# Reordering the head and the tail of the expert layer in a two-layer attention and mixture-of-experts kernel

## The chip, the cores and the metric

The kernel runs on one core of a Trainium2 chip. The metric is the time of one execution on the device in microseconds. Its engines are TensorE (PE), VectorE (DVE), ScalarE (ACT), GpSimd (POOL) and SyncE (SP), each with a queue of its own that is worked off in the order written; they meet through semaphores.

## The reference

Two blocks of cross attention, each with a feed-forward layer behind it, over x of shape (2, 512, 128). Only the last layer is touched by the change; it is a mixture of 8 experts with the two best per token:

```python
def _L1_ffn_ref(x, w_gate, W1, b1, W2, b2):
    flat_x = x.reshape(-1, D)
    gate = jax.nn.softmax(flat_x @ w_gate.T, axis=-1)
    topk_scores, topk_idx = jax.lax.top_k(gate, TOP_K)
    cw = (jax.nn.one_hot(topk_idx, N_EXPERTS) * topk_scores[..., None]).sum(axis=1)
    h = jax.nn.gelu(jnp.einsum('td,edh->teh', flat_x, W1) + b1, approximate=False)
    y = jnp.einsum('teh,ehd->ted', h, W2) + b2
    out = jnp.einsum('ted,te->td', y, cw)
...
x = x + _L1_ffn_ref(_layernorm(x, axis=-1), ...)
```

## The kernel before, in words

The 1024 tokens lie as [128 partitions, 2 batch rows, 4 tiles, 128]. The earlier layers end with x in SBUF, each token's mean and inverse deviation beside it, and a copy of these rows in DRAM (table). The last layer computes only the chosen experts: the 2048 pairs of token and expert are sorted by expert and each expert's list is filled up to a multiple of 128. This gives at most 23 slots (SLOTS) of 128 rows, and each slot has one expert.

A slot n passes through these steps; each helper is one entry in the queue of its engine:
- GpSimd gathers the slot's 128 rows from table by an indirect DMA into xg (L379). It issues 12 gathers ahead (AHEAD), and from the 13th on alternates one gather with one scatter of a finished slot (L388, into returned), for the first 19 slots (BY_DMA).
- VectorE normalizes the rows: normalize_slots (L1246).
- TensorE turns them: turn_slots (L563), after it has read the slot's expert into a register (L822). VectorE brings the result from PSUM to SBUF: take_xgT (L1253). Before the product VectorE also copies the expert's first weight into a fixed place: stage_w1 (L1241), whose register read is L1238.
- TensorE: product1 (4 matmuls, recorded as 8 passes); ScalarE: four GELUs (L547); TensorE: product2.
- VectorE multiplies by the gate weight of each row and leaves y_out: take_y (L1259).
- Slots 0 to 18 go back by GpSimd's scatter. The last four (BY_TENSOR) are added by TensorE into PSUM banks 3 and 6, one for each batch row: give_back, 8 matmuls of 2 passes. The same two banks first take the second biases times the gate weights: second_biases.

The matmuls and turns are issued in helpers, so that all have line L560 or L563; operands tell them apart: "xgT,w_now" is product1, "w,hT" product2, "setup,xg" a turn of a slot, "part_hot,row_hot" the shares, "wo1T,bothT" the second biases, "zeros" filler matmuls that keep the engine busy.

The gate weights of the rows come from a chain on VectorE: take_weights takes the softmax's sum, its reciprocal and the product (L1174 to L1176), weighs the two picks (L1178), adds them to both (L1181, for the second biases) and sums them (L1182). split_weights cuts the result into three half-precision pieces (L1186 to L1190), mark_parts spreads them over rows and slots (L1195), TensorE sums them into row_weight (shares), and read_weights reads that (L1204). Nothing of y_out can be formed before it.

The order within each engine is written by hand. The functions below have it: on VectorE the calls behind stage_w1(0), on TensorE the loop behind turn_slots(0). Most steps of the gate chain are wrapped in done(), which makes VectorE's queue wait until that instruction has finished.

At the end SyncE and ScalarE wait until all scatters have landed and load the returned blocks, four of 256 KB, one for each of two picks k and two batch rows b (L304 for b = 0, L553 for b = 1). VectorE adds the two PSUM banks to x (L1291) and then the blocks (L1299), and SyncE writes the result out, one DMA for each batch row (L308).

Of the kernel before, what the change touches and what calls it, by code (L numbers as in the profile page):

```python
# [8 lines left out]
ALU = mybir.AluOpType  # L9
# [4 lines left out]
B = 2  # L14
# [46 lines left out]
def two_layers(nc, i, out):  # L61

    ctx = ExitStack()
    with ctx:
# [3 lines left out]
        def sem(name):  # L68
            return ctx.enter_context(nc.semaphore(name))
# [186 lines left out]
        tile_ready, row_ready, order_psum = sem("tile_ready"), sem("row_ready"), sem("order_psum")  # L256
        fetch_ready, dest_ready, expert_ready = sem("fetch_ready"), sem("dest_ready"), sem("expert_ready")
        gexp_arg, gexp_ready, off_row_ready = sem("gexp_arg"), sem("gexp_ready"), sem("off_row_ready")
        first_added, row_by_act, normal_ready = sem("first_added"), sem("row_by_act"), sem("normal_ready")
        zeroed, token_in, token_ready, part_ready = sem("zeroed"), sem("token_in"), sem("token_ready"), sem("part_ready")  # L260
        share_psum, both_ready, both_psum, bothT_ready = sem("share_psum"), sem("both_ready"), sem("both_psum"), sem("bothT_ready")
        row_weight_ready, nothing_ready, summed, half_added = (
# [132 lines left out]
        def _(act):  # L395
# [140 lines left out]

            act.wait_ge(expert_ready, 1)
            for n in range(SLOTS):
                if n == 1:
                    act.wait_ge(both_psum, 1)  # L540
                    copy(bothT[:, :], bank(3)[0:B * T * E, 0:P]).then_inc(bothT_ready, 1)
                which = act.value_load(expert[0:1, n:n + 1], min_val=0, max_val=E - 1)
                act.wait_ge(mm1_done, n + 1)
                if n >= 3:
                    act.wait_ge(y_psum, n - 2)
                for c in range(FC):
                    nc.scalar.activation(hT[:, n % 3, c, :], bank((5, 7)[n % 2])[:, P * c:P * c + P], ACT.Gelu,  # L547
                                         bias=b1[:, bass.ds(which, 1), c]).then_inc(gelu_done, 1)
# [9 lines left out]
        def _(pe):  # L558
# [321 lines left out]

            pe.wait_ge(w2_in, 16)
            turn_slots(0)
            turn_slots(1)
            for j in range(SLOTS + 1):
                if j < SLOTS:
                    product1(j)
                if j == 0:
                    turn_both()
                    shares()
                if j == 1:  # L890
                    second_biases()
                if j + 2 < SLOTS:
                    turn_slots(j + 2)
                if j >= 1:
                    product2(j - 1)
                if j - 2 >= BY_DMA:
                    give_back(j - 2)
            give_back(SLOTS - 1)
# [3 lines left out]
        def _(dve):  # L902
# [265 lines left out]
                dve.wait_ge(rstd_ready, B * 4)  # L1168
                v.tensor_tensor(g_shift[:, :], g_shift[:, :], wide(moments[:, :, :, 1], E), ALU.mult).then_inc(gexp_arg, 1)

            def take_weights():

                dve.wait_ge(gexp_ready, 1)
                done(v.tensor_reduce(g_small[:, 1], g_prob[:, :], X, ALU.add))  # L1174
                done(v.reciprocal(g_small[:, 2], g_small[:, 1]))
                done(v.tensor_tensor(g_prob[:, :], g_prob[:, :], wide(g_small[:, 2], E), ALU.mult))  # L1176
                for b in range(B):
                    last = v.tensor_tensor(weigh[:, b], picked[:, b],  # L1178
                                           g_prob[:, b].unsqueeze(1).to_broadcast([P, TOP, T, E]), ALU.mult)
                done(last)  # L1180
                v.tensor_tensor(both[:, :], weigh[:, :, 0], weigh[:, :, 1], ALU.add).then_inc(both_ready, 1)  # L1181
                done(v.tensor_reduce(weight[:, :], weigh[:, :], X, ALU.add))  # L1182

            def split_weights():

                done(v.tensor_tensor(part[:, 0, :], weight[:, :].rearrange("p b k t -> p (b k t)"), share, ALU.mult))  # L1186
                for c in range(PIECES):
                    done(v.tensor_copy(piece[:, c, :], part[:, c, :]))
                    if c + 1 < PIECES:
                        done(v.tensor_tensor(part[:, c + 1, :], part[:, c, :], piece[:, c, :], ALU.subtract))  # L1190
# [71 lines left out]
            dve.wait_ge(expert_ready, 1)  # L1262
            dve.wait_ge(w1_in, 16)
            stage_w1(0)
            take_weights()
            split_weights()
            normalize_slots(0)
            mark_parts()
            take_xgT(0)
            normalize_slots(1)  # L1270
            stage_w1(1)
            for n in range(2, FIRST_ROWS):
                normalize_slots(n)
            read_weights()
            for j in range(SLOTS + 1):
                if j + 1 < SLOTS:
                    take_xgT(j + 1)
                if j + 2 < SLOTS:
                    stage_w1(j + 2)
                if j >= 1:  # L1280
                    take_y(j - 1)
                if j + FIRST_ROWS < SLOTS:
# [4 lines left out]
                    mark_tokens(TOKENS_AT.index(j))  # L1287

            for b in range(B):
                dve.wait_ge(summed, b + 1)  # L1290
                v.tensor_tensor(x[:, b], by_tile(bank(SUM_BANKS[b])), x[:, b], ALU.add).then_inc(first_added, 1)  # L1291
            for b in range(B):
                for k in range(TOP):
                    dve.wait_ge(back_in[TOP * b + k], 16)
                    if k == 0:
                        dve.wait_ge(first_added, b + 1)
                    else:
                        dve.wait_ge(half_added, b + 1)
                    v.tensor_tensor((x, xn)[k][:, b], by_tile(back[:, k, b]), x[:, b], ALU.add).then_inc(  # L1299
                        (half_added, res_ready)[k], 1)  # L1300


NAMES = ["x", "xT", "setup0", "setup1", "setup2", "gate_T", "wq1", "wk1", "wv1", "wo1T", "wo1", "bo1", "w1", "w2", "b2", "token"]
# [90 lines left out]
```

## Time and profile before

| | us |
|---|---|
| median of three runs | 145.74 |
| lowest and highest | 145.35, 150.77 |
| the profiled execution | 144.92 |
| its span | 143.1 |
| mean granted clock of TensorE | 0.984 |

The span is the time between the first and the last record of the profiled execution; 1.8 us lie around it. The profile has a page (busy time by engine, the chain that ended last, groups of instructions) and a trace that can be asked for a timeline, for stretches, and for what one line or tile did. Times in the views are microseconds from the start of the span. The expert layer takes from about 74 us to the end.

### The profile page before, as it was taken

The page shows a single profiled execution, that of the slowest core. Times are in us where ns is not written, and L with a number is a line of the kernel's source. Part 1 is how long each engine was busy: PE and PEld are TensorE (multiplying, and loading weights), DVE is VectorE, ACT ScalarE, POOL GpSimd, SP SyncE. Part 2 cuts the span into 40 slices and gives each one's busy share as a digit, 9 for nine tenths or more (in the row PEclk, how much of TensorE's full clock was granted, in tenths as well). Part 3 has the DMA queues.
Part 4 walks back from the last instruction along what each step waited for, and adds up shares of the span by engine and source line. Part 5 has one row for each costly group of instructions (what it writes and reads, how often), then busy time and mean ns, then how long its engine had stood idle before and what let it go on. Part 6 is the DMA issues. An engine that isn't in the chain of part 4 may idle for free.

```text
span 143.1 us, 3052 instructions
## 1 busy us (share of the span) xinstructions
PE 125.3 (88%) x900; PEld 100.7 (70%) x900; DVE 94.6 (66%) x308; ACT 62.4 (44%) x175; POOL 70.7 (49%) x83
## 2 busy tenths in 40 slices
PE   6998999999999998898771389999999999999930
PEld 2663897645777585786330376999999999999920
DVE  6697775625469999987777832666677776620082
ACT  1202244724627645468924033655556655543000
POOL 0142126000032775494967777877787877771000
PEclk9999999999999999999999779999999999999998
DMA  5999989991030000002202122111122222112603
GB/s 88 369 295 357 235 321 431 364 323 46 0 121 30 0 0 0 2 5 74 76 1 55 42 55 60 56 49 47 48 46 38 55 37 50 54 42 83 230 0 149
DMA packets 7680, 15.51 MB, mean 108 GB/s; under 512 B 1134, under 2 KB 4590, under 8 KB 7408
## 3 DMA queue, kind: packets, MB, share of 16 engines
q1 hardware_dynamic: 5312, 10.99, 22.5%
q0 software_dynamic: 1344, 2.58, 7.9%
q10 hardware_dynamic: 1008, 1.73, 3.8%
q8 instruction: 8, 0.13, 0.4%
q14 instruction: 8, 0.07, 0.1%
HBM read 12.15 MB, written 3.35 MB: 108 GB/s over the span
## 4 chain that ended last, share of the span: by engine, by line
PE 62%; DVE 19%; POOL 8%; issue 6%; DVEq 1%; ACT 0%; POOLq 0%
PE psum L560 58%; PE psum L563 5%; POOL row_hot L363 4%; POOL probs L351 2%; DVE small L1035 2%; DVEq L1238 1%; DVE stats L914 1%; DVE shifted L1042 1%; DVE rows L1299 1%; DVE small L1047 1%; DVE small L1051 1%; DVE v_band L951 1%; POOL rows L358 1%; POOL rows L330 1%; DVE xg L1246 1%
## 5 line engine op out<-in xcount | busy, mean ns | idle before, releaser
L547 ACT ACTIVATE hT<-psum,setup 128x128 f32<-128x128 f32 x92 | 26.2, 368 | 28.1 <-PE psum L560 28.1
L379 POOL DMA_INDIRECT xg<-table,fetch x23 | 22.8, 991 | 7.9 <-issue 5.8
L560 PE MATMUL psum<-xgT,w_now 128*128 128x128 f32 x184 | 25.4, 282 | 0.5 <-DVE xgT L1253 0.5
L560 PE MATMUL psum<-w,hT 128*128 x184 | 24.3, 275 | 0.0
L560 PEld LDWEIGHTS psum<-xgT,w_now 128*128 128x128 f32 x184 | 23.2, 198 | 0.9 <-DVE xgT L1253 0.9
L388 POOL DMA_INDIRECT returned<-y_out,dest x19 | 19.9, 1048 | 5.8 <-issue 4.6
L560 PEld LDWEIGHTS psum<-w,hT 128*128 128x128 f32 x184 | 22.4, 192 | 0.0
L1259 DVE TENSOR_SCALAR y_out<-psum,row_weight 128x128 f32<-128x128 f32 x23 | 8.1, 350 | 18.4 <-PE psum L560 18.2
L329 POOL TENSOR_SCALAR var_eps<-rows 128x4 f32<-128x4 f32 x7 | 1.8, 256 | 32.0 <-DVE rows L917 32.0
L560 PE MATMUL psum<-zeros 128*128 128x512 f16 x54 | 15.2, 424 | 1.2 <-DVE zeros L934 1.2
L1241 DVE COPY w_now<-w 128x512 f32 x23 | 10.0, 434 | 2.9 <-issue 2.3
L563 PE MATMUL psum<-setup,xg 128*128 128x128 f32 x23 | 6.6, 287 | 5.4 <-DVE xg L1246 5.4
L351 POOL TENSOR_TENSOR probs<-shifted,small 128x512 f32<-128x512 f32 x8 | 8.4, 1051 | 5.3 <-DVE small L1051 3.8
L560 PEld LDWEIGHTS psum<-val,probs1T 128*128 128x128 f32 x64 | 7.9, 190 | 4.0 <-ACT probs1T L403 4.0
L560 PE MATMUL psum<-val,probs1T 128*128 128x136 f32 x64 | 9.4, 290 | 1.4 <-ACT probs1T L403 1.4
L560 PE MATMUL psum<-key,xT 128*128 128x32 f32 (+1 forms) x32 | 10.0, 441 | 0.5 <-DVE bias L955 0.4
L560 PEld LDWEIGHTS psum<-zeros 128*128 128x128 f16 x54 | 5.5, 110 | 6.9 <-issue 2.2
L563 PEld LDWEIGHTS psum<-setup,xg 128*128 128x128 f32 x23 | 3.3, 144 | 6.8 <-DVE xg L1246 6.0
L1246 DVE TENSOR_SCALAR xg<-xg 128x128 f32<-128x128 f32 x23 | 8.1, 355 | 0.0
L403 ACT ACTIVATE probs1T<-psum 128x512 f32<-128x512 f32 x8 | 4.8, 597 | 7.6 <-PE psum L563 7.6
L560 PE MATMUL psum<-y_out,late 128*128 128x128 f32 x64 | 7.6, 275 | 0.0
L560 PE MATMUL psum<-xT,gate_T 128*128 128x512 f32 x16 | 7.5, 601 | 0.0
(174 smaller groups left out, 219.7 us busy)
## 6 DMA issues: line engine op xcount, KB each, us to landing
w<-in_w SPq DMA_DIRECT2D x2, 2048.0 KB, 11.8
returned<-nothing SPq DMA_DIRECT2D x1, 1024.0 KB, 10.6
table<-rows SPq DMA_DIRECT2D x2, 260.0 KB, 3.4
xT<-in_xT ACTq DMA_DIRECT2D x2, 256.0 KB, 5.6
late<-in_x SPq DMA_DIRECT2D x2, 256.0 KB, 5.1
gate_T<-in_gate_T ACTq DMA_DIRECT2D x1, 512.0 KB, 9.8
wq<-in_wq SPq DMA_DIRECT2D x1, 512.0 KB, 10.6
wo1T<-in_wo1T SPq DMA_DIRECT2D x1, 512.0 KB, 11.0
```

The source lines that it names most:

```text
L351: pool.tensor_tensor(probs1[:, t % 2], shifted1[:, t % 3], small1[:, 2, t % 3, :].unsqueeze(2).to_broadcast([P, H, J]), ALU.mult).then_inc ...
L363: last = pool.tensor_scalar(row_hot[:, b, k, t, :], minus_lane[:, :], minus_row[:, b, k, t:t + 1], value[:, b, k, t:t + 1], ALU.is_equal, ...
L379: pool.indirect_dma_start(out=xg[:, j, :], out_offset=None, in_=table, in_offset=bass.IndirectOffsetOnAxis(ap=fetch[:, j:j + 1], axis=0)). ...
L388: pool.indirect_dma_start(out=returned, out_offset=bass.IndirectOffsetOnAxis(ap=dest[:, n:n + 1], axis=0), in_=y_out[:, n, :], in_offset=N ...
L403: return nc.scalar.activation(o, x, ACT.Copy)
L547: nc.scalar.activation(hT[:, n % 3, c, :], bank((5, 7)[n % 2])[:, P * c:P * c + P], ACT.Gelu, bias=b1[:, bass.ds(which, 1), c]).then_inc(g ...
L560: return nc.tensor.matmul(o, lhsT, rhs, start=start, stop=stop, skip_group_check=True)
L563: return nc.tensor.transpose(o, x, ident[0:k, 0:k])
L1035: v.tensor_reduce(small1[:, 0, t % 3, :], bank(SCORE_BANKS[t % 4]).rearrange("p (h j) -> p h j", j=J), X, ALU.max).then_inc(max1_done, 1)
L1241: v.tensor_copy(w1_now[:, n % 3, :], w1[:, bass.ds(which[n], 1), :].rearrange("d e f -> d (e f)")).then_inc(w1_ready, 1)
L1246: v.tensor_scalar(xg[:, n, 0:D], xg[:, n, 0:D], xg[:, n, D:D + 1], xg[:, n, D + 1:D + 2], ALU.subtract, ALU.mult).then_inc(normal_ready, 1)
L1259: v.tensor_scalar(y_out[:, n, :], bank(n % 2)[:, 0:D], row_weight[:, n:n + 1], 1.0 / UNIT, ALU.mult, ALU.mult).then_inc(y_ready, 1)
```

## The change

It changes the order of entries on three engines, and the order and places of the last adds. VectorE's take_weights is cut into take_probs, weigh_choice and take_weights, and between them stand the first slots' rows. The whole diff:

```diff
-        first_added, row_by_act, normal_ready = sem("first_added"), sem("row_by_act"), sem("normal_ready")
+        row_by_act, normal_ready = sem("row_by_act"), sem("normal_ready")
...
             for n in range(SLOTS):
-                if n == 1:
+                if n == 2:
                     act.wait_ge(both_psum, 1)
                     copy(bothT[:, :], bank(3)[0:B * T * E, 0:P]).then_inc(bothT_ready, 1)
...
             pe.wait_ge(w2_in, 16)
             turn_slots(0)
-            turn_slots(1)
             for j in range(SLOTS + 1):
                 if j < SLOTS:
                     product1(j)
-                if j == 0:
-                    turn_both()
-                    shares()
-                if j == 1:
-                    second_biases()
-                if j + 2 < SLOTS:
+                if j < 2:
+                    turn_slots(j + 1)
+                elif j + 2 < SLOTS:
                     turn_slots(j + 2)
                 if j >= 1:
                     product2(j - 1)
+                if j == 1:
+                    turn_both()
+                    shares()
+                    turn_slots(3)
+                if j == 2:
+                    second_biases()
                 if j - 2 >= BY_DMA:
                     give_back(j - 2)
             give_back(SLOTS - 1)
...
-            def take_weights():
+            def take_probs():
 
                 dve.wait_ge(gexp_ready, 1)
                 done(v.tensor_reduce(g_small[:, 1], g_prob[:, :], X, ALU.add))
                 done(v.reciprocal(g_small[:, 2], g_small[:, 1]))
                 done(v.tensor_tensor(g_prob[:, :], g_prob[:, :], wide(g_small[:, 2], E), ALU.mult))
+
+            def weigh_choice():
+
                 for b in range(B):
                     last = v.tensor_tensor(weigh[:, b], picked[:, b],
                                            g_prob[:, b].unsqueeze(1).to_broadcast([P, TOP, T, E]), ALU.mult)
                 done(last)
                 v.tensor_tensor(both[:, :], weigh[:, :, 0], weigh[:, :, 1], ALU.add).then_inc(both_ready, 1)
+
+            def take_weights():
+
                 done(v.tensor_reduce(weight[:, :], weigh[:, :], X, ALU.add))
+                done(v.tensor_tensor(part[:, 0, :], weight[:, :].rearrange("p b k t -> p (b k t)"), share, ALU.mult))
 
             def split_weights():
 
-                done(v.tensor_tensor(part[:, 0, :], weight[:, :].rearrange("p b k t -> p (b k t)"), share, ALU.mult))
                 for c in range(PIECES):
                     done(v.tensor_copy(piece[:, c, :], part[:, c, :]))
                     if c + 1 < PIECES:
...
             stage_w1(0)
+            take_probs()
+            normalize_slots(0)
+            weigh_choice()
+            take_xgT(0)
             take_weights()
-            split_weights()
-            normalize_slots(0)
-            mark_parts()
-            take_xgT(0)
             normalize_slots(1)
             stage_w1(1)
-            for n in range(2, FIRST_ROWS):
+            take_xgT(1)
+            split_weights()
+            normalize_slots(2)
+            stage_w1(2)
+            mark_parts()
+            for n in range(3, FIRST_ROWS):
                 normalize_slots(n)
-            read_weights()
             for j in range(SLOTS + 1):
-                if j + 1 < SLOTS:
+                if 1 <= j < SLOTS - 1:
                     take_xgT(j + 1)
-                if j + 2 < SLOTS:
+                if 1 <= j < SLOTS - 2:
                     stage_w1(j + 2)
+                if j == 1:
+                    read_weights()
                 if j >= 1:
                     take_y(j - 1)
...
             for b in range(B):
-                dve.wait_ge(summed, b + 1)
-                v.tensor_tensor(x[:, b], by_tile(bank(SUM_BANKS[b])), x[:, b], ALU.add).then_inc(first_added, 1)
-            for b in range(B):
                 for k in range(TOP):
                     dve.wait_ge(back_in[TOP * b + k], 16)
-                    if k == 0:
-                        dve.wait_ge(first_added, b + 1)
-                    else:
-                        dve.wait_ge(half_added, b + 1)
-                    v.tensor_tensor((x, xn)[k][:, b], by_tile(back[:, k, b]), x[:, b], ALU.add).then_inc(
-                        (half_added, res_ready)[k], 1)
+                    if k > 0:
+                        dve.wait_ge(half_added, TOP * b + k)
+                    v.tensor_tensor(x[:, b], by_tile(back[:, k, b]), x[:, b], ALU.add).then_inc(half_added, 1)
+                dve.wait_ge(half_added, TOP * (b + 1))
+                dve.wait_ge(summed, b + 1)
+                v.tensor_tensor(xn[:, b], by_tile(bank(SUM_BANKS[b])), x[:, b], ALU.add).then_inc(res_ready, 1)
```

## Rows read from the trace of the kernel before

**Rows 1.** The page's first part: busy time, share and instructions by engine.
```profile
PE 125.3 (88%) x900; PEld 100.7 (70%) x900; DVE 94.6 (66%) x308; ACT 62.4 (44%) x175; POOL 70.7 (49%) x83
```

**Rows 2.** Chain of waits that ended last: start, length, what it was.
```profile
90.06 1.79 PE psum L560 x16
...
124.61 12.52 PE psum L560 x112
```

**Rows 3.** Timeline, VectorE, 75 to 81 us: start, busy, engine, line, operation.
```profile
76.95 0.36 DVE L1178 TENSOR_TENSOR weigh<-picked,g_prob 128x64 f32<-128x64 f32 x2
77.34 0.23 DVE L1181 TENSOR_TENSOR both<-weigh 128x64 f32<-128x64 f32 x1
...
78.01 0.17 DVE L1188 CAST piece<-part 128x16 f16<-128x16 f32 x1
...
79.06 0.34 DVE L1246 TENSOR_SCALAR xg<-xg 128x128 f32<-128x128 f32 x1
79.32 1.35 DVE L1195 TENSOR_TENSOR part_hot<-tile_hot,piece 128x1104 f16<-128x1104 f16 x1
80.59 0.28 DVE L1253 COPY xgT<-psum 128x128 f32<-128x128 f32 x1
```

**Rows 4.** Timeline, TensorE, 73 to 92 us.
```profile
73.17 2.32 PE L560 MATMUL psum<-zeros 128*128 128x512 f16 x10
...
81.45 1.91 PE L560 MATMUL psum<-xgT,w_now 128*128 128x128 f32 x8
83.37 0.95 PE L560 MATMUL psum<-part_hot,row_hot 128*128 128x69 f16 x16
85.93 1.98 PE L560 MATMUL psum<-wo1T,bothT 64*128 64x512 f32 x4
...
90.80 1.06 PE L560 MATMUL psum<-xgT,w_now 128*128 128x128 f32 x8
```

**Rows 5.** A stretch: us, busy (count) by engine, granted clock, DMA share, GB/s.
```profile
80.50:81.00 0.50, 0.00 (x0) 0.00 (x0) 0.50 (x3) 0.00 (x0) 0.42 (x1) 0.52 0.12 33
```

**Rows 6.** Timeline of the tail, SyncE's queue and VectorE.
```profile
130.44 0.82 SPq L304 DMA_DIRECT2D late<-returned  x2
...
136.26 0.69 DVE L1291 TENSOR_TENSOR rows<-psum,rows 128x512 f32<-128x512 f32 x1 [2.33 <-PE psum L560]
...
137.76 0.68 DVE L1299 TENSOR_TENSOR rows<-late,rows 128x512 f32<-128x512 f32 x1
138.54 0.69 DVE L1299 TENSOR_TENSOR xn<-late,rows 128x512 f32<-128x512 f32 x1
...
139.94 0.69 DVE L1299 TENSOR_TENSOR xn<-late,rows 128x512 f32<-128x512 f32 x1
```

**Rows 7.** Timeline of GpSimd: 3 of its 42 issues.
```profile
74.06 1.23 POOL L379 DMA_INDIRECT xg<-table,fetch  x1 [1.23 <-DVE fetch L1155]
...
90.62 1.02 POOL L388 DMA_INDIRECT returned<-y_out,dest  x1 [0.31 <-issue]
...
128.25 0.98 POOL L388 DMA_INDIRECT returned<-y_out,dest  x1 [0.30 <-issue]
```

**Rows 8.** L379's issue ns (min/median/max); issue to landing of L379, L304, L553.
```profile
L379 POOL DMA_INDIRECT xg<-table,fetch x23: 940/969/1241, 74.1 to 116.6; - x23
...
DMA to landing us min/median/max: 2.4/2.7/3.6
...
DMA to landing us min/median/max: 3.0/3.4/3.9
...
DMA to landing us min/median/max: 3.3/3.7/4.2
```

**Rows 9.** Timeline, VectorE: two copies that waited for their expert read.
```profile
84.36 0.23 DVE L1204 TENSOR_REDUCE row_weight<-psum 128x23 f32<-128x69 f32 x1 [2.39 <-PE psum L560]
...
85.10 0.48 DVE L1241 COPY w_now<-w 128x512 f32 x1 [0.31 <-issue]
...
102.51 0.44 DVE L1241 COPY w_now<-w 128x512 f32 x1 [0.82 <-issue]
```

## The prediction

> **What bounds the kernel now.** I read four views. The page's busy shares come first: TensorE is busy 88% of the span, with VectorE at 66% and GpSimd at 49% [rows 1]. A share over the whole span settles nothing, so the chain of waits comes next. Through the expert loop it is TensorE alone: one slot after another, 16 matmul passes in 1.79 us from 90.06 on, with the turn about 1.90 us a slot, and then an unbroken 12.52 us to the last matmul at 137.13 [rows 2]. Only two places of the last layer are not TensorE's: the head before the loop gets going, and the tail behind the last matmul. The change edits these two.
>
> The head, read from the timeline, stands in [rows 3] (VectorE) and [rows 4] (TensorE). TensorE runs fillers until 75.49 (73.17 + 2.32) and then waits for the rows of slot 0, which VectorE normalizes only at 79.06, behind the whole chain from the gate's sum to the third piece. The first product starts at 81.45. After that it does the shares (to 84.32) and the second biases, and product1(3), the first slot that runs in the steady pitch in both versions, starts at 90.80. In this stretch the granted clock also fell to 0.5, at about 80.5, 5 us after the last filler (0.52 in the half microsecond from there); the first product took 1.91 us for what takes 1.06 at 90.80 [rows 4, 5].
>
> The tail is in [rows 6]. The bank of batch row 0 is added at 136.26, then that of batch row 1, then four landed blocks one after another, the last from 139.94 to 140.63. What is left, 2.5 us to the end of the span, is the output DMA.
>
> A third thing is on no chain of waits today, and I think it decides the result: GpSimd's queue. Its first gather starts at 74.06 and its last scatter at 128.25 [rows 7]. It has 42 issues, and before those shown from the loop it sat idle for 0.30 us only, in which it waited for nothing, so it is full. The four loads of the returned blocks are issued only when all scatters have landed, from 130.44 on [rows 6], and take 3.0 to 3.9 us (SyncE's) and 3.3 to 4.2 us (ScalarE's) to land [rows 8]. Today they are in by about 135.1 and cover nothing up, because VectorE turns to them at 137.76.
>
> **The change, part 1: the head.** Nothing is computed more or less. On VectorE normalize_slots(0) moves ahead of weighing, take_xgT(0) ahead of the weights' sum, and slots 1 and 2 ahead of mark_parts. On TensorE product1(1) and product2(0) move ahead of turn_both and the shares, and the second biases behind product2(1). I walk both queues.
>
> - normalize(0) takes the place of weigh at 76.95 and runs to 77.29 (0.34 as at 79.06). Its gather started at 74.06; gathers land 2.4 to 3.6 us after issue, 2.7 in the median [rows 8], so at 76.5 to 77.7. I take 76.8. If it were 77.7 the head would be 0.7 us later.
> - The turn takes 0.33, to 77.68. Meanwhile VectorE weighs; the step from the start of weigh to the start of both is 0.39 and both lasts 0.23 [rows 3]: 77.22 + 0.39 + 0.23 = 77.84. take_xgT(0), 0.28, ends at 78.12 and product1(0) starts at 78.16, **3.3 us earlier** than 81.45.
> - The weights' sum and the first part take 0.5 (both ends at 77.57, the first piece starts at 78.01: 0.44 and a hand-over), to 78.6; then normalize(1). stage_w1(1) first has to read the slot's expert into a register. Before, this ran under mark_parts; now it stands behind a chain whose every step waits for the one before. Its price is bounded by two rows: 0.74 us from row_weight at 84.36 to w_now at 85.10, and 1.11 us at 102.51, where the engine sat idle for 0.82 behind a take_xgT of 0.29 [rows 9]. I take the middle, 0.9: the copy starts at 79.5 and ends at 79.9.
> - take_xgT(1) goes to 80.2 and product1(1) can start at 80.25. Then come the remaining pieces, 1.05 (78.01 to 79.06), to 81.25; normalize(2) and another expert read with its copy, 0.9 + 0.43, to 82.55; and mark_parts, 1.35 [rows 3], to 83.9.
> - TensorE has by then done product1(1), turn(2), product2(0) and turn_both. The shares run 83.9 to 84.85 (0.95 as at 83.37 [rows 4]). So the shares end **0.5 us later** than now, but two quarters of expert work that stood behind them are done.
> - Behind them remain turn(3) 0.3, product1(2) 0.9, turn(4) 0.1, product2(1) 0.9 (halves of the 1.79 in [rows 2]) and the biases 1.98 [rows 4]: 84.85 + 4.2 = 89.05 for product1(3), against 90.80. The head gives **1.75 us**.
>
> That holds if the clock stays at 1.00. TensorE now stands from 75.49 to 78.16 with one turn in it, 2.7 us, where the fall at 80.5 came after two such stretches with one turn between. If it falls anyway, product1(1) and product2(0) cost about 0.85 more each (1.91 less 1.06), of which the wait for mark_parts hides about one, and the gain shrinks to about 1.0. So the head gives 1.0 to 1.75.
>
> Past the head, ScalarE's copy of both moves from ahead of slot 1 to ahead of slot 2, 0.27 us on an engine that idles in each slot: nothing. If the cover were gone it would cost 0.3.
>
> GpSimd does not follow. Its first 13 gathers are issued back to back, and only then comes scatter 0, at 90.62 [rows 7], although y_out(0) now stands right behind the shares and no longer behind the biases. The queue is full before and after, so its last scatter stays at 128.25, and the return loads at 130.44. The gathers still arrive in time: the last is issued at 116.6 and lands by 119.3, at the latest by 120.2 [rows 8]; it is normalized beside the product of slot 19, which 16 slots of 1.90 behind 90.80 is at 121.2, now 119.5, and its own product comes three slots later.
>
> **Part 2: the tail.** The new order is: two blocks of batch row 0, its bank; two blocks of batch row 1, its bank. The number of adds stays six; only one bank is added ahead of the second row's blocks. Taken alone, with TensorE where it is: bank 0 at 136.26, next add 0.62 later (138.54 to 139.94 is one step of each kind, 1.40, less 0.78), then two steps of 0.78 where each reads what the last wrote (137.76 to 138.54), and 0.69 for the last [rows 6]: 139.13 against 140.63, **1.5 us** less.
>
> With TensorE 1.75 earlier bank 0 is ready at about 134.5, and the loads now are late next. Block (0, 0) lands at 130.44 + 3.0 = 133.45, block (1, 0) at about 130.8 + 3.9 = 134.7 [rows 6, 8]. Its add ends at 135.4, bank 0 is added at 135.5, then 0.62 + 0.78 + 0.78 + 0.69 = 2.87 gives 138.4. Against 140.63 that is **2.2 us**, and not 1.5 + 1.75 = 3.25: 1 us of the head's gain is spent waiting for GpSimd's scatters. A head gain of 0.75 already gives all of the 2.2, so neither the clock nor the register reads matter for the result. SyncE issues row 0's output at 136.2 rather than 139.26, clear of the second; the second's tail stays about 2.5 us.
>
> Sum: span 143.1 - 2.2 = 140.9, the profiled execution 144.92 - 2.2 = 142.7. That execution was 0.8 below the median of the runs, 145.74, so I forecast **143.5 us**.
>
> **Rivals.**
> 1. The return loads don't bind. If GpSimd's queue ended about 1 us sooner, or its blocks landed earlier, both gains add up: 3.25 less, 142.5 (142.0 with the last scatters' landings short too). Against it stands the 0.30 us of idle before each issue. For it: the landings of the same size differ by 0.9 [rows 8]. Chance 0.2.
> 2. The head gives nothing: mark_parts, which now stands behind slots 1 and 2, comes late by another 1.75 us (gather 0 landing at 77.7, both register reads at 1.11, and the clock at half, 0.7 + 0.4 + 0.75). Then only the tail's 1.5 is left: 144.2. Chance 0.2.
> 3. Slower: GpSimd's descriptors are held up by VectorE, whose copies the change shifts by about 1.75 us against GpSimd's fixed beat. The gathers' issues took 0.94 to 1.24, 0.97 in the median [rows 8], so a held one costs about 0.27. If 8 more of the 42 issues are held the 2.2 is gone; if all are, 11 us come on top: 143.5 + 11.3 = 154.8. Against it: 23 copies of w_now run in the same stretch today and the median is 0.03 above the shortest, so most don't hurt, and copies recur every 1.90 against a beat of 2.6 us (1.3 for each of a gather and a scatter), so any shift meets about as many of them as before. Chance 0.05.
> The Trainium skill ("SBUF — State Buffer", the section "SBUF: two separate sides") says that a DMA from GpSimd's queue cannot have its descriptors written while VectorE runs an fp32 copy from SBUF to SBUF, with about 620 ns becoming about 3100. By that rule one hit would add up to 2.5 us, and one would do to cancel the forecast. This trace doesn't agree in size: with 23 such copies among them no gather's issue took longer than 1.24 [rows 8].
>
> **How the numbers follow.** My own case holds 0.55 (142.9 to 144.0), the rivals 0.2, 0.2 and 0.05. The range, 142.2 to 144.9, takes in rivals 1 and 2 with some run-to-run spread and leaves out rival 3. Two per cent, about what a measurement of this kernel can tell from no change, is 2.9 us, so below 142.8 is faster: most of rival 1 and a little of my case, 0.22. Slower than 148.7 needs rival 3 nearly whole: 0.03. Within 2%: 0.75.
>
> **What would show it.** In the changed profile: product1(0) at about 78.2 and product1(3) at about 89; mark_parts ending near 83.9 and the shares behind it; the last scatter still at about 128.3 and the return loads at 130.4; TensorE ending near 135.4; the two bank adds at about 135.5 and 137.7, with VectorE waiting for a DMA ahead of the first. A last scatter at 127 or earlier would break my central step (rival 1), one past 129 rival 3's way; a shares end beyond 86 makes it rival 2.

## The result, and the profile after

| | before | changed |
|---|---|---|
| median in the first comparison (5 runs each), us | 145.74 | 144.74 |
| ratio, with its 95% interval | 1 | 0.9936 (0.9909 to 0.9963) |
| the profiled execution, us | 144.92 | 144.74 |
| its span | 143.1 | 142.8 |
| median over four comparisons on several chips (30 runs) | | 144.8 |

The kernel became 0.6% faster, 0.9 us; 143.5 was forecast, 2.2 us less. The same kernel in three later comparisons gave 0.9977, 0.9908 and 0.9874. Its 30 executions reached from 142.6 to 146.7, while 82 of the 86 of the kernel before lay between 145.0 and 146.7. The ratios leave out executions far above a kernel's fastest, which drops nine of the 116 with the old head, at 148.9 to 150.8 us (none of the 97 with the new head took more than 147), but also trims some of the changed kernel's own wide spread, so medians stand beside them.

The head came out as forecast. The line numbers have shifted by the edit: L1249 is the copy into w_now, L1254 normalize_slots, L1261 take_xgT, L1203 mark_parts, L1308 the adds of the blocks and L1311 those of the banks. Timeline of the changed kernel, VectorE, GpSimd and TensorE, the rows that answer to [rows 3, 4]:

```profile
77.40 0.35 DVE L1254 TENSOR_SCALAR xg<-xg 128x128 f32<-128x128 f32 x1 [0.36 <-DMA xg<-table,fetch]
78.53 1.16 PE L560 MATMUL psum<-xgT,w_now 128*128 128x128 f32 x8 [0.40 <-DVE xgT L1261]
79.65 0.43 DVE L1249 COPY w_now<-w 128x512 f32 x1 [0.20 <-issue]
79.71 1.19 POOL L379 DMA_INDIRECT xg<-table,fetch  x1 [0.30 <-issue]
...
82.42 1.37 DVE L1203 TENSOR_TENSOR part_hot<-tile_hot,piece 128x1104 f16<-128x1104 f16 x1
82.45 0.95 POOL L379 DMA_INDIRECT xg<-table,fetch  x1 [0.30 <-issue]
83.85 0.72 PE L560 MATMUL psum<-part_hot,row_hot 128*128 128x69 f16 x16 [0.74 <-DVE part_hot L1203]
...
88.77 1.16 PE L560 MATMUL psum<-xgT,w_now 128*128 128x128 f32 x8
```

product1(0) starts at 78.53 (78.2 forecast), mark_parts ends at 83.79 (83.9), the shares at 84.57 (84.85), and product1(3), the last row, stands at 88.77 against 90.80: the head gives 2.03 us. That is one execution beside one. In three others of the changed kernel (e8, e11, e15) product1(3) starts at 87.89, 88.77 and 89.62, and in e12, which has the old head, at 91.32.

The tail did not. SyncE's queue, ScalarE's and VectorE in the same execution, against [rows 6]:

```profile
128.88 0.98 POOL L388 DMA_INDIRECT returned<-y_out,dest  x1 [0.30 <-issue]
...
131.07 1.52 SPq L304 DMA_DIRECT2D late<-returned  x2
131.07 1.52 ACTq L553 DMA_DIRECT2D late<-returned  x2
...
134.94 0.69 DVE L1308 TENSOR_TENSOR rows<-late,rows 128x512 f32<-128x512 f32 x1 [2.53 <-DMA late<-returned]
136.84 0.69 DVE L1308 TENSOR_TENSOR rows<-late,rows 128x512 f32<-128x512 f32 x1 [1.21 <-DMA late<-returned]
137.56 0.69 DVE L1311 TENSOR_TENSOR xn<-psum,rows 128x512 f32<-128x512 f32 x1
...
139.69 0.69 DVE L1311 TENSOR_TENSOR xn<-psum,rows 128x512 f32<-128x512 f32 x1
```

A block (k, b) holds pick k of batch row b. Before, VectorE waited for TensorE at 136.26. Now it waits for the load of block (0, 0), and again for block (1, 0), which lands only at 136.8 where 134.7 was forecast. TensorE has finished by then, at 135.6. The last add ends at 140.38 against 140.63. SyncE's loads, issue to landing, where [rows 8] had 3.0 to 3.9:

```profile
L304 SPq DMA_DIRECT2D late<-returned x2: 340/741/1142, 131.1 to 131.4; - x2
...
DMA to landing us min/median/max: 3.8/4.6/5.4
```

So the new wait is the one that I had named, but longer. The experiments ask whether it really sets the time, and why it is so long.

### The profile page after: what moved, and what is told of

Read it like the earlier page. It is cut to its first block, busy times and chain, and to the rows that moved or that the text cites. A ratio compares the mean times of both kernels' runs of the same rounds, so it can differ in the third digit from the quotient of the medians.

```text
span 142.8 us, 3054 instructions
## 1 busy us (share of the span) xinstructions
PE 126.6 (89%) x900; PEld 100.1 (70%) x900; DVE 95.4 (67%) x308; ACT 62.7 (44%) x175; POOL 71.3 (50%) x83
## 4 chain that ended last, share of the span: by engine, by line
PE 49%; DVE 19%; POOL 12%; issue 8%; DMA 7%; POOLq 1%; DVEq 0%; ACT 0%; SPq 0%
PE psum L560 45%; PE psum L563 4%; POOL returned L388 4%; POOL row_hot L363 4%; DMA late<-returned 4%; POOL probs L351 2%; DVE small L1037 2%; DMA xg<-table,fetch 2%; DMA returned<-y_out,dest 2%; DVE rows L1308 1%; DVE stats L916 1%; DVE shifted L1044 1%; POOLq L64 1%; DVE xn L1311 1%; DVE small L1049 1%
## 5 line engine op out<-in xcount | busy, mean ns | idle before, releaser
L379 POOL DMA_INDIRECT xg<-table,fetch x23 | 23.0, 999 | 8.2 <-issue 5.5
L560 PE MATMUL psum<-xgT,w_now 128*128 128x128 f32 x184 | 24.9, 278 | 1.2 <-DVE xgT L1261 1.1
L560 PEld LDWEIGHTS psum<-xgT,w_now 128*128 128x128 f32 x184 | 22.4, 192 | 2.7 <-DVE xgT L1261 1.9
L560 PE MATMUL psum<-zeros 128*128 128x512 f16 x54 | 16.7, 457 | 1.2 <-DVE zeros L936 1.2
L1249 DVE COPY w_now<-w 128x512 f32 x23 | 10.4, 451 | 2.9 <-issue 2.6
L560 PEld LDWEIGHTS psum<-zeros 128*128 128x128 f16 x54 | 6.0, 118 | 8.1 <-issue 4.4
L1254 DVE TENSOR_SCALAR xg<-xg 128x128 f32<-128x128 f32 x23 | 8.6, 377 | 1.6 <-DMA xg<-table,fetch 1.5
L560 PEld LDWEIGHTS psum<-y_out,late 128*128 128x128 f32 x64 | 7.4, 192 | 0.0
```

The costliest lines, as they stand in the source:

```text
L379: pool.indirect_dma_start(out=xg[:, j, :], out_offset=None, in_=table, in_offset=bass.IndirectOffsetOnAxis(ap=fetch[:, j:j + 1], axis=0)). ...
L560: return nc.tensor.matmul(o, lhsT, rhs, start=start, stop=stop, skip_group_check=True)
L1249: v.tensor_copy(w1_now[:, n % 3, :], w1[:, bass.ds(which[n], 1), :].rearrange("d e f -> d (e f)")).then_inc(w1_ready, 1)
L1254: v.tensor_scalar(xg[:, n, 0:D], xg[:, n, 0:D], xg[:, n, D:D + 1], xg[:, n, D + 1:D + 2], ALU.subtract, ALU.mult).then_inc(normal_ready, 1)
```

## The experiments

Theory A: the landing of block (1, 0), and behind it GpSimd's queue, sets the end of the changed kernel. Theory B: TensorE and VectorE do. Theories C, D and E came up later. Ratios are to the kernel before in the same comparison. The changed kernel did not run beside e1 to e4; where they are set against it, its median over all comparisons, 144.8, is meant.

**The two parts, each alone.** e1 has the head of the kernel before and the changed tail, e2 the other way round. Their edits are the two halves of the diff above:

```diff
 # e1, VectorE's tail; everything else as before
-for b: bank(SUM_BANKS[b]) + x     then for b, for k: back[k, b] + x
+for b: (for k: back[k, b] + x), bank(SUM_BANKS[b]) + x
 # e2: the changed kernel with the "-" line
```

> The kernel before with only the new order of the last adds (blocks of a batch row, then its bank). Theory A, the landing of the return loads sets the end: the load of block (1,0) landed at 136.8 in the changed kernel, 5.4 us after its issue, against 3.9 in the kernel before. With 3.9 it is in at 134.7, bank 0 is added at 136.3 and the time falls by 1.5 us; with 5.4 it is in at 136.2, block (0,0) has long been added, bank 0 follows at about 136.9 and the time falls by about 0.9. Theory B, the tail is bound by TensorE and VectorE alone: 1.5 us less, whatever the loads do.

> The changed kernel with the old order of the last adds (both banks, then the four blocks). Theory A: TensorE's last matmuls end 1.7 us sooner, both banks are added by about 136.0 while the loads are still landing; of the blocks only (1,0), landing at about 136.8, holds VectorE up, and three adds of 0.7 follow it: last add ends at about 138.9, span about 141.3, so 1.5 us faster than the changed kernel (140.38 for its last add) and 1.7 faster than before. If the loads land 3.9 after issue, the same, since then TensorE sets it. Theory B, the new tail is worth 1.5 us by itself: this kernel is slower than the changed one by up to 1.5 us.

e1: 0.992 (0.9892 to 0.9949), 1.2 us less, between the two expectations; it doesn't tell them apart. e2: 0.9894 (0.9828 to 0.996, four executions), a median of 143.85 and a profiled span of 141.2, where A said 141.3. By B, e2 had to be slower than the changed kernel, by up to 1.5 us; its median is 1 us lower. Neither part alone gave clearly less than both together, as A has it. e2's tail:

```profile
130.23 1.53 SPq L304 DMA_DIRECT2D late<-returned  x2
130.24 1.53 ACTq L553 DMA_DIRECT2D late<-returned  x2
...
136.61 0.69 DVE L1313 TENSOR_TENSOR xn<-late,rows 128x512 f32<-128x512 f32 x1 [0.46 <-DVE rows L1313]
...
138.00 0.69 DVE L1313 TENSOR_TENSOR xn<-late,rows 128x512 f32<-128x512 f32 x1
```

The banks are added at 133.97 and 134.86, while the loads are in flight. With the add of block (1, 0) itself, three adds are left once that block is in, where the changed kernel has five. A had one step wrong here: the block did not hold VectorE up. It landed at 136.0 (5.4 us after its issue at 130.6), while VectorE was still adding block (0, 0). The 0.46 us before 136.61 stands in e7 at the same place with the loads already landed, so it is no wait for a load; what it is stays open. So with the old head the new order of the adds is a gain (e1), and with the new head it is probably a loss; e6 below shows that more clearly.

**Slack on TensorE.** Four filler matmuls ahead of the last give_back, in the changed kernel (e9) and in the kernel before (e10):

```diff
+            stay_busy(4, 2)
             give_back(SLOTS - 1)
```

> The changed kernel with four filler matmuls (about 0.9 us) on TensorE ahead of its very last give_back, so that both bank sums come 0.9 us later. Theory A, the landing of block (1,0) sets the end: the sums have 1 us or more of slack in a typical execution, so the time stays as that of the changed kernel in this call, within 0.3 us. Theory B, TensorE sets the end: 0.9 us slower.

> The same four filler matmuls in the kernel before, as the control. Both theories say 0.9 us slower than before, since there the bank sums are what VectorE waits for.

e10: 1.0073 (1.0055 to 1.0091), 1.1 us slower. e9: 0.9915 (0.9883 to 0.9947), and 0.9908 (0.9876 to 0.994) for the changed kernel without fillers in the same comparison: 0.1 us by the ratios and 0.4 by the medians (144.9 and 144.53). The fillers cost a microsecond where TensorE sets the end, and little or nothing where the loads do. B falls, and e9's profile shows why: VectorE waits for the blocks of row 0, and when it turns to the first bank at 137.93 the sums, ready at 136.9 behind the fillers, are there already:

```profile
134.09 1.03 PE L560 MATMUL psum<-zeros 128*128 128x512 f16 x4
134.95 1.95 PE L560 MATMUL psum<-y_out,late 128*128 128x128 f32 x16
136.41 1.49 DVE L1309 TENSOR_TENSOR rows<-late,rows 128x512 f32<-128x512 f32 x2 [3.55 <-DMA late<-returned]
137.93 0.69 DVE L1312 TENSOR_TENSOR xn<-psum,rows 128x512 f32<-128x512 f32 x1
```

**GpSimd's queue shorter and longer.** e5 leaves out two scatters, so that the rows of two slots are missing in the output; e4 has one more.

```diff
 # e5
-                if AHEAD <= j < AHEAD + BY_DMA:
+                if AHEAD <= j < AHEAD + BY_DMA - 2:
-            wait_ge(y_sent, 16 * BY_DMA)        (SyncE and ScalarE)
+            wait_ge(y_sent, 16 * (BY_DMA - 2))
 # e4
-BY_TENSOR = 4
+BY_TENSOR = 3
```

> The changed kernel without GpSimd's last two scatters, and the return loads wait for 17 instead of 19: the rows of slots 17 and 18 are missing from the output. Everything else is as it was. Theory A, GpSimd's queue through the return loads sets the end: the loads are issued 2.6 us sooner (128.5 against 131.1), the block that lands last before bank 0 is in by 134.2, TensorE's sums are ready at 134.4, and the last add ends at 134.5 + 0.62 + 0.78 + 0.78 + 0.69 = 137.4 instead of 140.4: 2.6 to 3.0 us faster than the changed kernel. Theory B, the tail is bound by TensorE and VectorE: no difference.

> The changed kernel with BY_TENSOR 3: one slot more goes back by GpSimd's scatter and one fewer by TensorE. Theory A, GpSimd's queue sets the end through the return loads: 1.3 us slower than the changed kernel (one more scatter), although TensorE has 16 matmul passes (1.9 us) less. Theory B, TensorE sets the end: up to 1.9 us faster.

e5: 0.9698 (0.9663 to 0.9732), a median of 141.0: 3.8 us below the changed kernel's 144.8 over all its runs (and 4.5 below its 145.48 in the same comparison), more than the 2.6 to 3.0 expected, and its four executions lay within 1.0 us. VectorE again waits for TensorE:

```profile
127.93 0.81 SPq L304 DMA_DIRECT2D late<-returned  x2
...
131.45 1.48 DVE L1308 TENSOR_TENSOR rows<-late,rows 128x512 f32<-128x512 f32 x2
133.93 0.69 DVE L1311 TENSOR_TENSOR xn<-psum,rows 128x512 f32<-128x512 f32 x1 [1.00 <-PE psum L560]
```

Its profiled execution is 3.9 us below that of the kernel before (141.03 against 144.92), near the 3.5 that the head's 2.03 and the tail's 1.5 make together: with the loads out of the way both count. e4: 0.9942, a median of 145.22, 0.4 slower than 144.8 and not faster, though TensorE had 1.9 us less to do. In sign it is A's, in size it is less than its 1.3, and 0.4 us is within the spread of ten executions.

**The order of the adds.** If it costs to have three adds left from the late block on, two should cost less. e6 keeps the changed head and orders the adds banks, pick 0 of both rows, pick 1 of both rows; e12 is the same tail on the old head. The edit is shown against the old order of the adds:

```diff
-            for b in range(B):
-                for k in range(TOP):
+            for k in range(TOP):
+                for b in range(B):
                     dve.wait_ge(back_in[TOP * b + k], 16)
```

> The head of the changed kernel; the last adds are both banks, then pick 0 of both batch rows, then pick 1 of both. Theory A: behind the landing of block (1,0), at 136.6 in the head-only kernel, stand two adds instead of three, so the last ends at 136.6 + 0.61 + 0.69 = 137.9 instead of 138.7: 0.8 us faster than head-only, about 2 us faster than the changed kernel. Theory B: as head-only, since the number of adds is the same.

> The head of the kernel before, with the last adds in the order banks, pick 0 of both rows, pick 1 of both rows. Theory A: TensorE's sums are the last to come here, so the order of the loads' landing does not matter and only two steps of 0.78 turn into steps of 0.61: 0.3 us faster than before. That leaves some 2.5 us for the head once its landing no longer binds (the same tail with the changed head took 0.981 of before). Theory B, the order by picks is what is worth 1.9 per cent by itself, whatever the head: 142.7.

e6: 0.981 (0.9767 to 0.9853), a median of 142.49, 3.0 us less than before and 3.0 less than the changed kernel in the same comparison (145.48); it beats both kernels. e12: 0.9974 (0.9961 to 0.9988), 0.4 us: the order by itself is worth little, and the head 2.4 to 2.9 us once the loads don't bind (by the ratios and by the medians of e6 and e12). The tail of e6's profiled execution:

```profile
131.37 0.81 SPq L304 DMA_DIRECT2D late<-returned  x2
131.37 0.86 ACTq L553 DMA_DIRECT2D late<-returned  x2
133.78 0.69 DVE L1305 TENSOR_TENSOR rows<-psum,rows 128x512 f32<-128x512 f32 x1 [2.33 <-PE psum L560]
134.67 0.69 DVE L1305 TENSOR_TENSOR rows<-psum,rows 128x512 f32<-128x512 f32 x1 [0.20 <-PE psum L560]
135.28 1.28 DVE L1313 TENSOR_TENSOR rows<-late,rows 128x512 f32<-128x512 f32 x2
136.48 1.29 DVE L1313 TENSOR_TENSOR xn<-late,rows 128x512 f32<-128x512 f32 x2
```

The loads were issued 0.3 us later than in the changed kernel's first profile, and VectorE waits for none of them. The expectation for e6 counted from a landing of (1, 0) at 136.6 in e2, which was the start of an add and not a landing; that the time came out near it is in part luck.

**Where the spread comes from.** The changed kernel again, without an edit, three times (e8, e11, e15). Theory C: the head makes the spread.

> The changed kernel once more, beside the others on the same chip. Theory A and B both expect the ratio of 0.9936 again. What is open is how long its return loads take to land in another execution: 5.4 us as in its first profile if the new time at which they start is the cause, 3.9 as in the kernel before if it is chance. With 3.9 the span comes out 1.3 us shorter, about 141.5.

> The changed kernel, a third profiled execution. Two so far: block (1,0) landed at 136.8 and the execution took 144.74; it landed at 134.7 and it took 142.58. In both the time is the landing plus 7.9 us. Theory A: the third has the same sum, landing + 7.9 within 0.1 us, wherever the landing falls, and the executions spread over 3 us as before. Theory C, the spread comes from the head (the clock falling earlier or later, up to 1.1 us at the eighth product): product1(3) is then late by the same amount as the whole execution.

> The changed kernel beside these two on the same chip, for their comparison. Both theories: a ratio of 0.991 to 0.998, executions spread over 2 to 3 us, and time = landing of block (1,0) + 7.9 us in the profiled one.

| profiled execution | last scatter | loads issued | (1, 0) added from | time | time less that |
|---|---|---|---|---|---|
| forecast | 128.25 | 130.44 | 134.7 | 142.7 | 8.0 |
| e8 | 128.04 | 130.23 | 134.68 | 142.58 | 7.90 |
| first | 128.88 | 131.07 | 136.84 | 144.74 | 7.90 |
| e15 | 129.06 | 131.24 | 136.82 | 144.64 | 7.82 |
| e11 | 130.24 | 134.06 | 138.77 | 146.67 | 7.90 |

e8 is the forecast execution, to about 0.2 us in each of these steps:

```profile
130.23 0.96 SPq L304 DMA_DIRECT2D late<-returned  x2
...
134.68 0.69 DVE L1308 TENSOR_TENSOR rows<-late,rows 128x512 f32<-128x512 f32 x1 [0.63 <-DMA late<-returned]
135.41 0.69 DVE L1311 TENSOR_TENSOR xn<-psum,rows 128x512 f32<-128x512 f32 x1
...
137.53 0.69 DVE L1311 TENSOR_TENSOR xn<-psum,rows 128x512 f32<-128x512 f32 x1
```

It was also the fastest of all 30. The chain of waits that ended last shows where the executions differ. Its steps from the last scatter to the add of block (1, 0), in the first profile, in e8 and in e11:

```profile
128.88 2.17 DMA returned<-y_out,dest
131.45 5.37 DMA late<-returned
...
128.04 2.18 DMA returned<-y_out,dest
130.62 4.04 DMA late<-returned
...
130.24 3.81 DMA returned<-y_out,dest
134.45 4.30 DMA late<-returned
```

The time follows the landing over 4 us with a remainder that stays, in e4, e13 and e14 too (7.82, 7.90 and 7.82). The granted clock does not account for the spread: at 0.978 to 0.983 over the execution the changed kernel took anything from 142.58 to 145.97. The spread is made of three parts in a row: the last scatter shifts by up to 2.2 us, the loads are issued 2.2 us behind it, but 3.8 in e11, and block (1, 0) lands 4.0 to 5.4 us after its own issue.

As it was put, C falls: e11 has product1(3) at 88.77, just where the first profile has it, and took 1.9 us more. But part of e11's delay does come from the head, by another way than TensorE. mark_parts and a gather meet there, and e11 shows what the first profile (82.42 and 82.45) does not:

```profile
82.49 1.30 DVE L1203 TENSOR_TENSOR part_hot<-tile_hot,piece 128x1104 f16<-128x1104 f16 x1
82.53 2.08 POOL L379 DMA_INDIRECT xg<-table,fetch  x1 [0.30 <-issue]
```

The gather that began 0.04 us behind mark_parts took 2.08 us and not 0.95, and the last scatter of e11 stands 1.36 us behind that of the first profile. In e15, e9, e7 and e3 a gather that began 0.5 us behind mark_parts took 1.61 us. In the first profile, e8, e2, e5, e6 and e14 it began 0.02 to 0.03 us behind and took 0.94 or 0.95, as it did in all four profiles with the old head at 0.01. So the new head has the two meet so closely that an execution can fall on either side. No experiment moved mark_parts by itself, so the cause is read from these rows and not shown.

**Why the block lands late.** With the old head ScalarE still has slot 22's GELUs to dispatch when the scatters are in. It issued its loads 0.7 to 1.4 us behind SyncE's in e12, e1 and e10, but only 0.04 us behind in the profile of the kernel before. With the new head it mostly sits waiting, and both queues issue in the same 0.01 us. Theory D: their loads hold each other up. Theory E: they don't. e3 gives each queue one pick of both rows, e7 gives each queue one load of 512 KB (on e2's tail), e13 gives SyncE all four, e14 makes ScalarE copy for 0.65 us first.

```diff
 # e3:  SyncE (k, b) = (0,0), (0,1);  ScalarE (1,0), (1,1)
 # e7:  SyncE back[:, :, 0] in one load; ScalarE back[:, :, 1] in one load
 # e13: SyncE (0,0), (1,0), (0,1), (1,1); ScalarE none
 # e14
             act.wait_ge(y_sent, 16 * BY_DMA)
+            for n in range(2):
+                copy(off_row[:, n, :], lane).then_inc(off_row_ready, 1)
+                act.wait_ge(off_row_ready, marks[0] + n + 1)
```

> The changed kernel, but each queue loads one pick of both batch rows (SyncE (0,0) and (0,1), ScalarE (1,0) and (1,1)), so that both blocks of batch row 0 are the first of their queue. Theory A: both are in at about 135.0 and not 136.8, bank 0 is added at about 136.4 (137.56 in the changed kernel), the blocks of row 1 land at 136.8 and its bank at about 138.6: last add ends near 139.3, 1.1 us less. Theory B: nothing, within 0.3 us.

> The head-only kernel (old order of the adds), but each of the two queues loads both picks of its batch row in one DMA of 512 KB instead of two of 256 KB. It tells what makes the second load of each queue land 5.4 us after its queue's issue. If it is the long issue of the second DMA (1.14 us on both queues, where before it was 0.43), both loads land about 3.9 to 4.2 us after the issue and VectorE waits for nothing behind the banks: 0.5 us faster than head-only. If it is the moving of the bytes, the landing stays at 5.2 to 5.5, VectorE's first block add waits until 135.5, and the time is 0.3 us or more slower than head-only.

> The changed kernel, but SyncE issues all four return loads, row 0's two first. In nearly every profiled execution with the changed head both queues issue within 0.01 us of each other and block (1,0) lands 4.0 to 5.4 us after SyncE's second issue; in executions with the old head, where ScalarE came 0.7 us or more later, it took 3.0 to 3.4. Theory D, the two queues' loads hold each other up: here (1,0) lands within 3.5 us of its issue, bank 0 is added about 1 us sooner and the kernel is about 1 us faster than the changed one, unless row 1's blocks, now issued third and fourth, land later than 1.4 us behind it. Theory E, the landing is a matter of chance and of the bytes: no difference beyond 0.3 us.

> The changed kernel, but ScalarE does two copies of 0.37 us of its own between seeing the scatters landed and issuing its loads, so that they follow SyncE's by about 0.8 us as they did with the old head. Theory D: block (1,0) lands within 3.5 us of its issue, as in those executions, and the kernel is 0.5 to 1 us faster than the changed one. Theory E: as the changed one or up to 0.8 us slower.

e3: 0.9891 (0.9853 to 0.993), perhaps 0.3 us better than the changed kernel; expected was 1.1, and its profiled execution issued the loads 4.1 us behind the last scatter, so that it says little. e7: 0.9841 (0.981 to 0.9872), no worse than e2; but the two loads landed 5.5 and 5.7 us after an issue of 0.4 to 0.5. They carry twice the bytes; in e9 SyncE's two loads of 256 KB took 5.1 and 5.3 us with issues of 0.34 and 0.43. So a landing can be late without the long second issue of the first profile (1.14 us):

```profile
L302 SPq DMA_DIRECT2D late<-returned x1: 401/401/401, 131.1 to 131.1; - x1
...
DMA to landing us min/median/max: 5.5/5.5/5.5
```

e13: 0.9823 (0.9788 to 0.9858), a median of 143.46 beside e15's 144.66 and 0.9874 (0.9828 to 0.9919): one queue for all four is 1.2 us faster than two by the medians of six executions each, though the intervals of the ratios overlap. e14: 0.9934 (0.9907 to 0.9961), a median of 144.55: nothing gained. Its profile says little either: SyncE saw the scatters landed only 3.7 us behind the last one's issue, and block (1, 0) landed 3.9 us after its own. e13's tail:

```profile
131.38 2.13 SPq L305 DMA_DIRECT2D late<-returned  x4
133.96 0.69 DVE L1304 TENSOR_TENSOR rows<-late,rows 128x512 f32<-128x512 f32 x1 [1.25 <-DMA late<-returned]
135.58 0.69 DVE L1304 TENSOR_TENSOR rows<-late,rows 128x512 f32<-128x512 f32 x1 [0.93 <-DMA late<-returned]
```

Block (0, 0) is added 2.6 us and (1, 0) 4.2 us after the first issue, where the four profiles of the changed kernel have 3.1 to 4.0 and 4.5 to 5.8. The Trainium skill ("Trainium Kernel Development and Optimization", the section "Key Constraints") says that DMAs of all queues run on the same 16 DMA engines, so that a second queue saves only the time of issue. e13 fits that: with row 0's loads alone in front, they come sooner. That row 1's blocks then follow late enough not to be waited for was not sure beforehand. D is not shown: in neither of its two tests did block (1, 0) land within 3.5 us of its own issue, as D had said (about 3.8 in e13, 3.9 in e14), e14 gained nothing, and in the kernel before it took 3.9 too. What makes it 4.0 us in one execution and 5.4 in another stays open.

## Why the prediction was right and wrong

- **The head, 1.75 us: right, 2.03.** The order of its steps held to 0.4 us. Of the unsure prices, the expert read in front of stage_w1(1) took 0.74 (78.91 to 79.65), the lower end. The shares took 0.72 at full clock instead of 0.95. The granted clock fell to 0.5 in most profiles of this head, but at different places: over the fillers from 73.3 on in the first, from 79.5 on in e8, on both of the first products in e9 and e15 (2.08 us each), and in e14 not at all. In e9 and e15 product1(3) stands 11.2 us behind product1(0), against 10.24 in the first profile: 1 us, forecast as 0.75.
- **"The queue is full before and after", so the head's gain is capped: right.** e2, e5, e6 and e9 bear on it. The sum 1.5 + 1.75 = 3.25 was rightly refused, and e5, which leaves two scatters out, shows that it was there to be had.
- **The rows of the tail's adds: right.** From (1, 0) to the end of the last add the first profile has 140.38 - 136.84 = 3.54; my steps gave 0.69 + 0.1 + 2.87 = 3.66.
- **"Block (1, 0) at about 130.8 + 3.9 = 134.7": this step failed.** It is the term that was mis-sized. It took the last scatter (128.25), the 2.2 us to the issue and the 3.9 us of landing from the one execution before, in which nobody waited for any of the three. In four executions the block was added from 134.68, 136.82, 136.84 and 138.77, in the mean 136.8, 2.1 later than I said: about 0.8 of it by a later last scatter, 0.4 by a later issue behind it and 0.9 by a longer landing. All of it went to the time, since the remainder is fixed: 142.7 + 2.1 is the 144.8 that was measured. The 0.8 that I had added for the usual distance of the median from that profile hid part of it, so that 143.5 is off by less. e8 shows that the number was possible, and as the fastest of 30 also that it was the best case. Of the rivals one had the blocks landing earlier; none had them landing later, and this is what happened.
- **"The last scatter stays at 128.25": wrong by 0.6 in the first profile, by 2.0 in e11.** In the first profile GpSimd's first gather started at 74.42 and not 74.06, though TensorE and VectorE were at most 0.1 later, and the queue took 0.3 longer. Before, such a shift was hidden.
- **"The gathers still arrive in time": only just.** In the first profile VectorE waits 1.11 us for the last gather and TensorE 0.20 us behind it; in e11 TensorE waits 0.36 and 0.69. It cost nothing, because the loads set the end, but a further gain in the head would meet it.
- **"Neither the clock nor the register reads matter for the result": right in the main.** In e9 0.9 us more on TensorE cost 0.1 to 0.4. e14, with the clock at 1.00 throughout the head, took 144.52, and e15, with both first products at half clock, 144.64. The same holds for the range: it was built from uncertain costs in the head, of which none counted, and had only "some run-to-run spread" for the one path that did. Of the changed kernel's 30 executions 16 lie inside 142.2 to 144.9 and the others up to 1.8 above; as a gain, 2.2 was more than twice what came.
- **Rival 1** (the loads don't bind) and **rival 2** (the head gives nothing) did not happen. **Rival 3**, GpSimd's issues held up by VectorE, did not slow the kernel, but its mechanism is seen. In the first profile it is a single hit, at 79.71 (1.19 against 0.95 us, begun 0.06 behind a w_now copy). The Trainium skill's rule on this ("SBUF — State Buffer", "SBUF: two separate sides") agrees with that row in kind; the price there was 0.24 and not 2.5 us. Behind mark_parts it was 0.7 in e15 and 1.1 in e11, more than the 0.27 that I had taken from the trace before. From the first gather to the last scatter the queue took 54.46 us in the first profile and 55.68 in e11, against 54.19.

## What to carry to other kernels

When an edit moves the end from one engine to a transfer that had slack, the transfer's time in the old profile is one sample of something that nobody waited for. Look for its bad values in every DMA of that size in the trace, and forecast the middle of the sum, not the one seen: in the trace of the kernel before, two pairs of 256 KB loads among the many transfers at its start took 5.1 and 5.6 us in the median, and not 3.0 to 4.2. Order the last adds by what arrives last: the work that depends on nothing late goes first, and only what must goes behind the late block. Here the order that was right for the old head cost 2 to 3 us with the new one (e6 against the changed kernel), and a kernel whose end hangs on several DMAs in a row also loses its even times.

## What the runs showed of the hardware

The same four loads of 256 KB, issued by two queues in the same instant, landed between 3.1 us (e8) and 5.5 us (the first profile) after their issue in executions of the same kernel, and up to 6.0 in e9; a single load of 512 KB per queue took 5.5 and 5.7. From the issue of the last scatter to the point where SyncE saw all scatters landed it was 2.1 to 2.3 us in most profiled executions, but 3.2 in e6, 3.7 in e14, 3.8 in e11 and 4.1 in e3. An indirect gather's issue on GpSimd took 0.94 us at its shortest, 1.61 when it began 0.5 us behind a 1.3 us operation of VectorE (e15), and 2.08 when it began 0.04 us behind it (e11); at 0.02 to 0.03 us behind it took 0.95 at most. And a filler of 0.9 us on TensorE, the engine that was busy 89% of the span, cost 0.1 to 0.4 us where the loads set the end, and 1.1 where TensorE did.
